# The second top layer of a recommendation tower, computed with its features on partitions

## The chip, the cores and the metric

The kernel runs on the eight cores of one Trainium2 chip. Each core computes 64 of the 512 samples and writes its own 64 output values; the cores don't talk to each other. The metric is device time in microseconds (us) of the slowest core.

## The reference

Sixty-four embedding tables are read by `ids`, so that each sample has 64 fields of 16 numbers. Three layers of a compressed interaction network follow, and then a small network of three matrix products on top (shapes for all 512 samples):

```python
e = stack([tbl_f[ids[:, f]] for f in range(64)], axis=1)     # 512 x 64 x 16
h = e
for W in (W0, W1, W2):                                       # 128 features each
    h = einsum('bid,bjd,ijn->bnd', e, h, W)
    outs.append(h)
z = sum(concatenate(outs, axis=1), axis=-1)                  # 512 x 384
h = concatenate([z, dense_ctx], axis=1)                      # 512 x 400
h = maximum(h @ W_top1 + b_top1, 0)                          # 400 -> 512
h = maximum(h @ W_top2 + b_top2, 0)                          # 512 -> 256
y = h @ W_top3                                               # 256 -> 1
```

## The kernel before

A core holds its 64 samples x 16 dimensions as 1024 columns in two chunks of 512. Each engine has its own list of instructions, written out by hand in the order in which that engine runs them; semaphores tie the lists together. A function `place` is walked over 2 x 64 places on all engines: at each place TensorE fills one bank of `tps` with a product of the second interaction layer, and ScalarE or VectorE scales it out. Work of other stages is put in at numbered places. So nearly all of the time goes to the walk; the top network comes after it.

What follows the walk is one thread of steps. TensorE runs some matmuls to stay busy (`keep_warm`), adds the z1 part of the first top layer (`add_part(m, 0)`), forms the last sums g, adds the z2 part, waits for the two copies of g (ScalarE's and VectorE's `store_g`), computes z3 in 64 products with w2, turns z3 by one product with `halves`, and adds the z3 part. A product in float32 shows as two matmul records and two weight-load records. The first top layer has its features on partitions: four blocks of 128 features x 64 samples, in the four banks of `tps`. ScalarE takes each block out with a Relu and the bias as a column (L747), into `hid1`.

The second top layer has the samples on partitions (64) and its 256 features along the row, in the bank `acc`. Its bias goes in first, as a product of a row of ones with the bias row `bt2` (L923 and L924), between the z2 part and z3; the four products with `hid1` as weights come at the end (L946 to L949). VectorE then does the Relu and the multiplication with the last layer's weights, which lie there as 64 equal rows `wt3`, in one instruction (L623), and sums along the row (L625) to `y_out`, one value on each of 64 partitions. SyncE (SP) issues the store of `y_out` (L406) and waits for it; that wait is its last act.

SP issues the loads of the top weights (`top_loaded`, L390 to L399) and behind them the four loads of w2 (L403), when the buffers they go to are free, which is about 70 us ahead of the end. All matmuls show under L752, the helper `mm`.

Of the kernel before, what the change touches and what calls it, by code (L numbers as in the profile page):

```python
# [20 lines left out]
ALU = mybir.AluOpType  # L21
ACT = mybir.ActivationFunctionType
AX_X = mybir.AxisListType.X

CORES = 8
P = 128
FIELDS, DIM, BATCH = 64, 16, 512 // CORES
# [7 lines left out]
HIDDEN1, HIDDEN2, DENSE = 512, 256, 16  # L35
# [106 lines left out]
def build(nc, ins, out):  # L142
    with ExitStack() as ctx:
        def sb(name, shape, dt=F32):
            return ctx.enter_context(nc.sbuf_tensor(f"{name}_sb", shape, dt))
# [4 lines left out]
        def here():  # L150
            return -(-nc.sbuf_base // 32) * 32

        def psum(name, shape):
            return ctx.enter_context(nc.psum_tensor(name, shape, F32))

        def sem(name):
            return ctx.enter_context(nc.semaphore(name))
# [5 lines left out]
        ident = sb("ident", [P, P])  # L163
        mask = sb("mask", [P, HALF_B])
        mask8 = sb("mask8", [P, SUB_B])
        ones = sb("ones", [1, BATCH])
        w1_at = here()
        w1 = sb("w1", [P, FIELDS * NF])

# [40 lines left out]
        top = roll[:].rearrange("p r n -> p (r n)")  # L210
        wt1 = top[:, 0:3 * HIDDEN1].rearrange("p (k n) -> p k n", k=3)
        wt1_dense = top[0:DENSE, 1536:1536 + HIDDEN1]
        wt2 = top[:, 2048:2048 + 4 * HIDDEN2].rearrange("p (k n) -> p k n", k=4)
        dense = top[0:DENSE, 3072:3072 + BATCH]
        wt3 = top[0:BATCH, 3200:3200 + HIDDEN2]
        bt2 = top[0:1, 3456:3456 + HIDDEN2]
        bt1 = top[:, 3712:3716]
        y_flat = y[:].rearrange("p r n -> p (r n)")
        hid1 = y_flat[:, 0:4 * BATCH].rearrange("p (m n) -> p m n", m=4)
        hid2 = y_flat[0:BATCH, 512:512 + HIDDEN2]  # L220
        y_out = y_flat[0:BATCH, 1024:1025]
        z3_rows = y_flat[:, 1536:1536 + NF]

        acc = psum("acc", [P, CH])
# [3 lines left out]
        g_bank = psum("g_bank", [P, CH])  # L228
        side = psum("side", [P, CH])
# [3 lines left out]
        z2_ps = side[:, CH - BATCH:CH]  # L233
        z3_ps = xx_ps[:, 0:NF]
        z3_turned = xx_ps[:, 2 * NF:2 * NF + BATCH]
        hid2_ps = acc[0:BATCH, 0:HIDDEN2]

        ids_loaded = sem("ids_loaded")
        ident_loaded = sem("ident_loaded")
        masks_loaded = sem("masks_loaded")  # L240
        ones_ready = sem("ones_ready")
        w0_loaded = sem("w0_loaded")
        w0_back_loaded = sem("w0_back_loaded")
        w0_summed = sem("w0_summed")
# [7 lines left out]
        top_loaded = sem("top_loaded")  # L252
# [46 lines left out]
        hid1_done = sem("hid1_done")  # L299
        hid1_copied = sem("hid1_copied")  # L300
        hid2_done = sem("hid2_done")
        weighted = sem("weighted")
        y_ready = sem("y_ready")
        y_stored = sem("y_stored")

# [10 lines left out]
        def ring_place(unit, g, size):  # L316
            return (GROUPS * unit + g) % size
# [20 lines left out]
        @block.sync  # L338
        def _(sp):
            def load_w1(k):  # L340
                sp.dma_start(w1[:, w1_parts[k]], ins["w1_rows"][:, w1_parts[k]]).then_inc(w1_loaded[k], 16)  # L341

            def store_copies(x, step_rows, fields_a_step, stored):
                for at in range(0, COPIES, FIELDS):
                    fields = min(FIELDS, COPIES - at)
                    dst = x[at:at + fields, :].rearrange("(s f) (b d) -> (f b) s d", f=fields_a_step, d=DIM)
                    sp.dma_start(dst, step_rows[:, 0:fields // fields_a_step, :]).then_inc(stored, 16)

            def load_xx(x, cols):
                for v, turns in enumerate(TURNS):  # L350
                    for u, turn in enumerate(turns):
                        sp.dma_start(xx[u * FIELDS:(u + 1) * FIELDS, v, cols], x[turn:turn + FIELDS, :]).then_inc(xx_loaded, 16)  # L352

            def load_roll(unit, x, g):
                slot = ring_place(unit, g, ROLL)

                if GROUPS * unit + g >= ROLL:
                    sp.wait_ge(prod_ready, GROUPS * unit + g - ROLL + 1)
                first, height = (LAST_TURN, FIELDS) if g == WHOLE else (FIRST_TURN + g, P)
                sp.dma_start(roll[0:height, slot, UNIT_COLS[unit]], x[first:first + height, :]).then_inc(roll_loaded[slot], 16)  # L360

            sp.dma_start(ids[:], ins["row_ids"]).then_inc(ids_loaded, 16)

            sp.wait_ge(rows_known, 1)
            for k in range(W1_SOON):
                load_w1(k)

            sp.wait_ge(first_gathered, 16 * FIRST_STEPS)
            for k in range(W1_SOON, W1_PARTS):
                load_w1(k)  # L370

            sp.wait_ge(late_gathered, 16 * LATE_STEPS)
            store_copies(x_late, rows[:, 0:LATE_STEPS, :], LATE_F, x_late_stored)
            sp.wait_ge(x_late_stored, 48)
            load_xx(x_late, LATE)
            for g in range(GROUPS):
                load_roll(0, x_late, g)

            sp.wait_ge(next_gathered, 16 * NEXT_STEPS)
            store_copies(x_next, rows[:, LATE_STEPS:, :], NEXT_F, x_next_stored)  # L380
            sp.wait_ge(x_next_stored, 48)

            sp.wait_ge(first_prod_ready, GROUPS)
            sp.wait_ge(xcol_filled, 1)
            sp.wait_ge(xx_copied, 1)
            load_xx(x_next, ALL)
            for g in range(GROUPS):
                load_roll(1, x_next, g)


            sp.wait_ge(prod_ready, 2 * GROUPS)
            for dst, src in (
                (wt1, ins["W_top1"][0:3 * P, :].rearrange("(k p) n -> p k n", p=P)),
                (wt1_dense, ins["W_top1"][3 * P:3 * P + DENSE, :]),
                (wt2, ins["W_top2"].rearrange("(k p) n -> p k n", p=P)),
                (dense, ins["dense_rows"]), (wt3, ins["w_top3_rows"]),
                (bt1, ins["b_top1_cols"]), (bt2, ins["b_top2_row"]),
            ):
                sp.dma_start(dst, src).then_inc(top_loaded, 16)  # L399

            sp.wait_ge(prod_used, 2 * GROUPS)
            for k in range(W2_PARTS):
                part = slice(k * W2_F, (k + 1) * W2_F)  # L403
                sp.dma_start(w2[:, part], ins["w2_rows"][:, part, :]).then_inc(w2_loaded[k], 16)
            sp.wait_ge(y_ready, 1)
            sp.dma_start(out, y_out).then_inc(y_stored, 16)  # L406
            sp.wait_ge(y_stored, 16)

        @block.gpsimd
        def _(pool):  # L410
# [40 lines left out]
                pool.wait_ge(y_step, done)  # L451
                pool.tensor_tensor(h2t[:, s, :], ysum[:, s % 2, 0:NF], ysum[:, s % 2, NF:2 * NF], ALU.add).then_inc(h2t_ready, 1)

            pool.memset(ones[:], 1.0).then_inc(ones_ready, 1)
            pool.wait_ge(ids_loaded, 16)
            pool.tensor_tensor(rows_of[:], ids[:, 0, :], ids[:, 1, :], ALU.add).then_inc(rows_known, 1)
            pool.wait_ge(rows_known, 1)
# [24 lines left out]
        def _(dve):  # L482
# [97 lines left out]
            for v, turns in enumerate(TURNS):  # L580
                for u, turn in enumerate(turns):
                    done = dve.tensor_copy(xpair[:, :, v, u, :], xturn[:, :, turn:turn + FIELDS])
# [35 lines left out]
            finish_sub(SUBS - 1)  # L618
            store_g(SUBS - 1)

            dve.wait_ge(hid2_done, 1)
            dve.wait_ge(top_loaded, 16 * 7)
            dve.scalar_tensor_tensor(hid2, hid2_ps, 0.0, wt3, ALU.max, ALU.mult).then_inc(weighted, 1)  # L623
            dve.wait_ge(weighted, 1)
            dve.tensor_reduce(y_out, hid2, AX_X, ALU.add).then_inc(y_ready, 1)  # L625

        @block.scalar
        def _(act):
# [116 lines left out]
            for m in range(4):  # L745
                act.wait_ge(hid1_done, m + 1)
                act.activation(hid1[:, m, :], tps[:, m, 0:BATCH], ACT.Relu, bias=bt1[:, m:m + 1]).then_inc(hid1_copied, 1)  # L747

        @block.tensor
        def _(pe):  # L750
            def mm(out_, weights, moving, start=False, stop=False):
                return pe.matmul(out_, weights, moving, start=start, stop=stop, skip_group_check=True)  # L752
# [108 lines left out]
            for v in range(2):  # L861
                for s in range(HALF_SUB):
                    done = pe.transpose(xx_half[:, v, s * P:(s + 1) * P], xpair[:, s, v].rearrange("p u f -> p (u f)"), ident[:])
# [35 lines left out]
            def add_part(m, part):  # L899
                if part == 3:  # L900
                    return mm(tps[:, m, 0:BATCH], wt1_dense[:, m * P:(m + 1) * P], dense)
                return mm(tps[:, m, 0:BATCH], wt1[:, part, m * P:(m + 1) * P], z[:, part, :], start=part == 0, stop=part == 2)
# [17 lines left out]
            pe.wait_ge(z2_copied, 1)  # L920
            for m in range(4):
                add_part(m, 1)
            pe.wait_ge(ones_ready, 1)  # L923
            mm(hid2_ps, ones[:], bt2, start=True)  # L924

            pe.wait_ge(g_first_half, SUBS)
            pe.wait_ge(g_last_half, SUBS)
            for k in range(W2_PARTS):
                pe.wait_ge(w2_loaded[k], 16)
                for i in range(k * W2_F, (k + 1) * W2_F):  # L930
                    side_of = slice(i % 2 * BATCH, (i % 2 + 1) * BATCH)
                    done = mm(z3_ps[side_of, :], gsum[:, i, :], w2[:, i, :], start=i < 2, stop=i >= FIELDS - 2)
# [10 lines left out]
            pe.wait_ge(z3_copied, 1)  # L943
            for m in range(4):
                add_part(m, 2).then_inc(hid1_done, 1)
            for k in range(4):  # L946
                pe.wait_ge(hid1_copied, k + 1)
                done = mm(hid2_ps, hid1[:, k, :], wt2[:, k, :], stop=k == 3)
            done.then_inc(hid2_done, 1)  # L949


# [56 lines left out]
```

## Time and profile before

| | us |
|---|---|
| three timed runs | 196.6, 197.41 (median), 199.07 |
| the profiled execution, whole | 195.47 |
| its span, slowest core (core 2) | 193.6 |
| its spans, all cores | 188.6 to 193.6 |

The profile is one execution, taken on its slowest core. Times in it are in us from the start of the span, unless marked ns. PE is TensorE's matmuls, PEld its weight loads, DVE VectorE, ACT ScalarE, POOL GpSimd, and SPq the issuing of transfers on SyncE. Of TensorE, VectorE, ScalarE and GpSimd, busy shares of the span are 84%, 64%, 51% and 66%; what ends the span is told by the chain of waits, not by these.

### The profile page before, as it was taken

Reading aid. Unit: us, or ns where it says so; the run is one execution under the profiler, and the core shown is the slowest. Engines: PE = TensorE matmul, PEld = TensorE weight load, DVE = VectorE, ACT = ScalarE, POOL = GpSimd, SP = SyncE. Lnnn points to the kernel's source line nnn. Section 1 sums busy time; section 2 is a strip of 40 time slices with the busy share of each in tenths; the row PEclk is TensorE's granted clock in tenths of the full one; section 3 lists DMA queues with packets and bytes.
Section 4 is the critical chain, followed back from the end, with each engine's and each line's share of the span. In section 5 each row is a group of like instructions: output and inputs, shape, how many; then the busy total and the mean of one; then the engine's idle time right before and its main releaser. Section 6 shows DMA issues by size and latency. Waiting matters only on the chain.

```text
span 193.6 us, 2625 instructions; the slowest of 8 cores (188.6 to 193.6 us)
## 1 busy us (share of the span) xinstructions
PE 163.4 (84%) x767; PEld 123.2 (64%) x767; DVE 124.3 (64%) x322; ACT 98.9 (51%) x308; POOL 127.1 (66%) x112
## 2 busy tenths in 40 slices
PE   0074798986998799999999999999898998999930
PEld 0031685855886467676676688787685785889810
DVE  0006786857896148999799488578889889830010
ACT  0205157838385246637626578777576774710200
POOL 3778878889998947972694569787588587720000
PEclk9998599999998659988899999888999999999995
DMA  5991896481006479100000599920000000000000
GB/s 102 285 263 46 220 310 154 54 219 48 2 3 59 46 239 244 56 0 0 0 2 0 161 250 300 333 120 0 3 2 2 0 0 0 0 3 3 0 0 0
DMA packets 16031, 17.08 MB, mean 88 GB/s; under 512 B 9729, under 2 KB 12354, under 8 KB 15378
## 3 DMA queue, kind: packets, MB, share of 16 engines
q1 hardware_dynamic: 14050, 14.46, 27.2%
q10 hardware_dynamic: 944, 2.20, 4.2%
q0 software_dynamic: 1024, 0.26, 1.9%
q8 instruction: 6, 0.10, 0.2%
q14 instruction: 7, 0.06, 0.1%
HBM read 16.43 MB, written 0.49 MB: 87 GB/s over the span
## 4 chain that ended last, share of the span: by engine, by line
PE 63%; DVE 10%; issue 9%; DMA 5%; POOL 5%; SPq 4%; ACT 1%
PE tps L752 43%; PE acc L752 12%; PE xx_ps L752 4%; POOL xa_sb L412 3%; DVE parts_sb L569 3%; PE g_bank L752 3%; DMA xa_sb<-tables,rows_of_sb 2%; DVE h2t_sb L546 2%; SPq L341 2%; DVE prod_sb L490 2%; DVE ysum_sb L543 2%; DMA xx_sb<-x_late 1%; PE side L752 1%; DMA ids_sb<-row_ids 1%; SPq L352 1%
## 5 line engine op out<-in xcount | busy, mean ns | idle before, releaser
L671 ACT ACTIVATE y_sb<-tps,xcol_sb 128x128 f32<-128x128 f32 x260 | 73.2, 378 | 46.2 <-PE tps L752 46.0
L437 POOL TENSOR_TENSOR ysum_sb<-ysum_sb,y_sb 128x512 f32<-128x512 f32 x49 | 64.6, 1318 | 26.5 <-ACT y_sb L671 22.8
L569 DVE SCALAR_TENSOR_TENSOR parts_sb<-tps,xcol_sb,parts_sb 128x128 f32<-128x128 f32 x236 | 66.0, 340 | 24.7 <-PE tps L752 22.3
L752 PE MATMUL tps<-w_hi_sb,h_hi_sb 128*128 128x512 f32 x128 | 57.0, 446 | 2.6 <-ACT y_sb L671 1.9
L752 PE MATMUL tps<-w_hi_sb,h_lo_sb 128*128 128x512 f32 x128 | 52.6, 411 | 0.0
L752 PE MATMUL tps<-w_lo_sb,h_hi_sb 128*128 128x512 f32 x128 | 52.6, 411 | 0.0
L752 PEld LDWEIGHTS tps<-w_hi_sb,h_hi_sb 128*128 128x128 f32 x128 | 25.6, 200 | 13.8 <-issue 7.6
L412 POOL DMA_INDIRECT rows_sb<-tables,rows_of_sb x24 | 28.2, 1175 | 6.6 <-issue 5.8
L752 PEld LDWEIGHTS tps<-w_hi_sb,h_lo_sb 128*128 128x128 f32 x128 | 25.6, 200 | 6.0 <-DVE h_lo_sb L524 0.2
L752 PEld LDWEIGHTS tps<-w_lo_sb,h_hi_sb 128*128 128x128 f32 x128 | 25.6, 200 | 5.9 <-issue 1.1
L752 PE MATMUL acc<-prod_sb,w_sb 128*128 128x256 f32 (+1 forms) x80 | 25.8, 453 | 0.2 <-DVE prod_sb L490 0.2
L752 PEld LDWEIGHTS acc<-prod_sb,w_sb 128*128 128x128 f32 x80 | 15.8, 204 | 4.9 <-issue 2.2
L684 ACT ACTIVATE w_hi_sb<-w_sb 128x1024 fp32r<-128x1024 f32 x8 | 8.5, 1058 | 12.7 <-DMA w_sb<-w_rows 12.1
L752 PE MATMUL tps<-w_back_sb,ident_sb 128*128 128x512 f32 x6 | 4.8, 963 | 10.7 <-DMA w_back_sb<-w_back 10.7
L434 POOL TENSOR_TENSOR ysum_sb<-y_sb 128x512 f32<-128x512 f32 x8 | 10.8, 1351 | 3.3 <-ACT y_sb L671 3.3
L574 DVE TENSOR_TENSOR w_sb<-w_sb,w_back_sb 128x1920 f32<-128x1920 f32 x1 | 2.2, 2157 | 16.0 <-DMA w_end_sb<-w_end 16.0
L490 DVE TENSOR_TENSOR prod_sb<-roll_sb,xx_sb 128x1024 f32<-128x1024 f32 x8 | 11.0, 1378 | 0.0
L530 DVE TENSOR_TENSOR w_lo_sb<-w_sb,w_hi_sb 128x1024 fp32r<-128x1024 f32 x8 | 9.7, 1213 | 1.2 <-ACT w_hi_sb L684 1.2
L752 PEld LDWEIGHTS tps<-w_back_sb,ident_sb 128*128 128x128 f32 x6 | 1.8, 328 | 12.8 <-issue 12.8
L412 POOL DMA_INDIRECT xa_sb<-tables,rows_of_sb x8 | 7.7, 964 | 2.4 <-issue 2.1
L623 DVE SCALAR_TENSOR_TENSOR y_sb<-acc,roll_sb 64x256 f32<-64x256 f32 x1 | 0.4, 416 | 12.5 <-PE acc L752 12.5
L440 POOL TENSOR_TENSOR ysum_sb<-ysum_sb 128x256 f32<-128x256 f32 x8 | 7.7, 956 | 0.6
(83 smaller groups left out, 155.2 us busy)
## 6 DMA issues: line engine op xcount, KB each, us to landing
w_sb<-w_rows SPq DMA_DIRECT2D x8, 512.0 KB, 6.8
w_sb<-w_rows SPq DMA_DIRECT2D x4, 1024.0 KB, 12.1
roll_sb<-x_next SPq DMA_DIRECT2D x8, 256.0 KB
w_sb<-w_tiles ACTq DMA_DIRECT2D x2, 512.0 KB
w_back_sb<-w_back ACTq DMA_DIRECT2D x1, 1024.0 KB, 8.9
roll_sb<-x_late SPq DMA_DIRECT2D x8, 128.0 KB
roll_sb<-W_top SPq DMA_DIRECT2D x1, 768.0 KB
xx_sb<-x_next SPq DMA_DIRECT2D x4, 128.0 KB
```

What stands on the lines that cost most here:

```text
L341: sp.dma_start(w1[:, w1_parts[k]], ins["w1_rows"][:, w1_parts[k]]).then_inc(w1_loaded[k], 16)
L412: pool.indirect_dma_start(dst, None, ins["tables"], bass.IndirectOffsetOnAxis(ap=rows_of[:, step:step + 1].bitcast(U32), axis=0)).then_inc ...
L434: pool.tensor_tensor(total, y[:, (number - 1) % Y_RING], y[:, number % Y_RING], ALU.add).then_inc(y_step, 1)
L437: pool.tensor_tensor(total, total, y[:, number % Y_RING], ALU.add).then_inc(y_step, 1)
L440: pool.tensor_tensor(total[:, 0:HALF], total[:, 0:HALF], total[:, HALF:CH], ALU.add).then_inc(y_step, 1)
L490: dve.tensor_tensor(prod[:, slot, :, cols], both, x, ALU.mult).then_inc(ready, 1)
L530: dve.tensor_tensor(w1_lo[:, w1_parts[k]], w1[:, w1_parts[k]], w1_hi[:, w1_parts[k]].bitcast(F32), ALU.subtract).then_inc(w1_lo_ready, 1)
L543: dve.tensor_tensor(ysum[:, s % 2, 0:HALF], ysum[:, s % 2, 0:HALF], parts[:, s % 2].rearrange("p u n -> p (u n)"), ALU.add).then_inc(joine ...
L569: dve.scalar_tensor_tensor(part, bank, scale, part, ALU.mult, ALU.add).then_inc(d_done, 1)
L671: done = act.activation(y[:, number % Y_RING, u * NF:(u + 1) * NF], tps[:, p % RING, u * NF:(u + 1) * NF], ACT.Copy, scale=xcol[:, t, s % ...
L684: act.activation(w1_hi[:, w1_parts[k]], w1[:, w1_parts[k]], ACT.Copy).then_inc(w1_hi_ready, 1)
L752: return pe.matmul(out_, weights, moving, start=start, stop=stop, skip_group_check=True)
```

## The change

The second top layer is computed the other way round: the weights `wt2` are the stationary side and `hid1` the moving one, in two halves of 128 features x 64 samples, each with four products. The first half goes to `acc`, the second to `g_bank`. Its bias is loaded as two columns, and ScalarE adds it in a Relu for each half (as for the first layer). The last layer becomes a matmul too: two products with one column of weights each, into one partition of `side`. VectorE copies the resulting row of 64 values out, and it is stored as one row. The product with the ones, the ones, VectorE's two instructions and the repeated rows of weights go away.

```diff
-        wt3 = top[0:BATCH, 3200:3200 + HIDDEN2]
-        bt2 = top[0:1, 3456:3456 + HIDDEN2]
+        wt3 = top[:, 3200:3202]
+        bt2 = top[:, 3204:3206]
...
-        hid2 = y_flat[0:BATCH, 512:512 + HIDDEN2]
-        y_out = y_flat[0:BATCH, 1024:1025]
+        hid2 = y_flat[:, 512:512 + 2 * BATCH].rearrange("p (m n) -> p m n", m=2)
+        y_out = y_flat[0:1, 1024:1024 + BATCH]
...
-        hid2_ps = acc[0:BATCH, 0:HIDDEN2]
+        hid2_ps = (acc[:, 0:BATCH], g_bank[:, 0:BATCH])
+        y_ps = side[0:1, 0:BATCH]
...
-                (dense, ins["dense_rows"]), (wt3, ins["w_top3_rows"]),
-                (bt1, ins["b_top1_cols"]), (bt2, ins["b_top2_row"]),
+                (dense, ins["dense_rows"]), (wt3, ins["w_top3_cols"]),
+                (bt1, ins["b_top1_cols"]), (bt2, ins["b_top2_cols"]),
...
             sp.wait_ge(y_ready, 1)
-            sp.dma_start(out, y_out).then_inc(y_stored, 16)
+            sp.dma_start(out.rearrange("b o -> o b"), y_out).then_inc(y_stored, 16)
             sp.wait_ge(y_stored, 16)
...
-            pool.memset(ones[:], 1.0).then_inc(ones_ready, 1)
...
-            dve.wait_ge(hid2_done, 1)
-            dve.wait_ge(top_loaded, 16 * 7)
-            dve.scalar_tensor_tensor(hid2, hid2_ps, 0.0, wt3, ALU.max, ALU.mult).then_inc(weighted, 1)
-            dve.wait_ge(weighted, 1)
-            dve.tensor_reduce(y_out, hid2, AX_X, ALU.add).then_inc(y_ready, 1)
+            dve.wait_ge(y_filled, 1)
+            dve.tensor_copy(y_out, y_ps).then_inc(y_ready, 1)
...
+            for m in range(2):
+                act.wait_ge(hid2_done, m + 1)
+                act.activation(hid2[:, m, :], hid2_ps[m], ACT.Relu, bias=bt2[:, m:m + 1]).then_inc(hid2_copied, 1)
...
-            pe.wait_ge(ones_ready, 1)
-            mm(hid2_ps, ones[:], bt2, start=True)
-
...
-            for k in range(4):
-                pe.wait_ge(hid1_copied, k + 1)
-                done = mm(hid2_ps, hid1[:, k, :], wt2[:, k, :], stop=k == 3)
-            done.then_inc(hid2_done, 1)
+            for m in range(2):
+                for k in range(4):
+                    pe.wait_ge(hid1_copied, k + 1)
+                    done = mm(hid2_ps[m], wt2[:, k, m * P:(m + 1) * P], hid1[:, k, :], start=k == 0, stop=k == 3)
+                done.then_inc(hid2_done, 1)
+            for m in range(2):
+                pe.wait_ge(hid2_copied, m + 1)
+                done = mm(y_ps, wt3[:, m:m + 1], hid2[:, m, :], start=m == 0, stop=m == 1)
+            done.then_inc(y_filled, 1)
```

## Rows read from the trace of the kernel before

**Rows 1.** Spans and mean granted TensorE clock, slowest core

```profile
core 2: 193.6 us, clock 0.915
```

**Rows 2.** Chain that ended last, its end: start, us, what

```profile
173.48 0.57 PE acc L752 x2
174.05 7.14 PE xx_ps L752 x128
...
182.14 1.62 PE tps L752 x12
183.76 1.89 PE acc L752 x8
...
185.66 0.43 DVE y_sb L623
...
186.11 0.41 DVE y_sb L625
```

**Rows 3.** Timeline, 171 to 187 us: start, us, engine, line, operation

```profile
171.85 0.23 ACT L738 ACTIVATE z_sb<-side 128x64 f32<-128x64 f32 x1 [3.54 <-PE side L752]
...
172.37 0.97 PEld L752 LDWEIGHTS tps<-z_sb,roll_sb 128*128 128x128 f32 x8 [0.33 <-ACT z_sb L738]
...
172.48 0.61 ACT L680 ACTIVATE gsum_sb<-g_bank 128x256 f32<-128x256 f32 x1 [0.40 <-PE xx_ps L752]
172.52 0.60 DVE L535 COPY gsum_sb<-xx_ps 128x256 f32<-128x256 f32 x1 [1.15 <-PE xx_ps L752]
...
181.70 0.43 PE L752 MATMUL xx_ps<-halves_sb,y_sb 128*128 128x64 f32 x2
...
182.65 0.97 PEld L752 LDWEIGHTS tps<-z_sb,roll_sb 128*128 128x128 f32 x8
...
183.18 0.93 ACT L747 ACTIVATE y_sb<-tps,roll_sb 128x64 f32<-128x64 f32 x4 [0.79 <-PE tps L752]
...
183.69 1.94 PE L752 MATMUL acc<-roll_sb,y_sb 128*64 128x256 f32 x8
...
186.55 0.52 SPq L406 DMA_DIRECT2D out<-y_sb  x1
```

**Rows 4.** DMA view of 187.6 to 188.6 us

```profile
DMA  0000032122110000000000000000000000000000
...
DMA packets 80, 0.00 MB, mean 0 GB/s; under 512 B 80, under 2 KB 80, under 8 KB 80
...
out<-y_sb SPq DMA_DIRECT2D x1, 0.2 KB, 6.7
```

**Rows 5.** DMA view of 59 to 69 us, and SP's timeline

```profile
GB/s 0 0 0 0 3 105 118 105 101 118 108 109 100 96 83 75 86 65 45 24 4 0 0 0 0 0 0 0 0 0 0 164 246 131 82 287 172 180 229 139
DMA packets 5416, 0.74 MB, mean 74 GB/s; under 512 B 5216, under 2 KB 5216, under 8 KB 5415
...
65.59 2.37 SPq L352 DMA_DIRECT2D xx_sb<-x_next  x4
```

**Rows 6.** By tile, roll_sb: duration in ns, min/median/max

```profile
L752 PEld LDWEIGHTS tps<-z_sb,roll_sb x24: 186/192/192, 170.3 to 183.4; 128*128 128x128 f32 x24
L752 PE MATMUL tps<-z_sb,roll_sb x24: 218/275/323, 170.5 to 183.5; 128*128 128x64 f32 x24
...
L747 ACT ACTIVATE y_sb<-tps,roll_sb x4: 307/314/316, 183.2 to 183.8; 128x64 f32<-128x64 f32 x4
```

**Rows 7.** VectorE's groups by shape: busy, mean ns of one

```profile
L582 DVE COPY xpair_sb<-xturn_sb 128x128 f32<-128x128 f32 x4 | 0.6, 211 | 0.0
```

**Rows 8.** DMA views of 105 to 127 and 127 to 186 us

```profile
DMA packets 1762, 5.47 MB, mean 249 GB/s; under 512 B 291, under 2 KB 868, under 8 KB 1268
...
DMA packets 39, 0.23 MB, mean 4 GB/s; under 512 B 14, under 2 KB 14, under 8 KB 14
```

**Rows 9.** DMA issues: KB each, us to landing

```profile
ids_sb<-row_ids SPq DMA_DIRECT2D x1, 32.0 KB, 2.4
```

**Rows 10.** Window: busy of PE, PEld, DVE, ACT, POOL; granted clock; DMA share

```profile
171.40:186.60 15.20, 14.23 (x171) 12.03 (x170) 1.42 (x3) 2.26 (x8) 0.00 (x0) 1.00 0.01 2
```

More of the change, by code:

```diff
@@ L165, in build @@
         mask8 = sb("mask8", [P, SUB_B])
-        ones = sb("ones", [1, BATCH])
         w1_at = here()
@@ L240, in build @@
         masks_loaded = sem("masks_loaded")
-        ones_ready = sem("ones_ready")
         w0_loaded = sem("w0_loaded")
@@ L301, in build @@
         hid2_done = sem("hid2_done")
-        weighted = sem("weighted")
+        hid2_copied = sem("hid2_copied")
+        y_filled = sem("y_filled")
         y_ready = sem("y_ready")
@@ L974 @@
     shared["w2_rows"] = np.ascontiguousarray(f["L0_rec_W2"].reshape(FIELDS, NF, NF).transpose(1, 0, 2))
-    shared["w_top3_rows"] = np.ascontiguousarray(np.repeat(f["W_top3"].T, BATCH, axis=0))
+    shared["w_top3_cols"] = np.ascontiguousarray(f["W_top3"].reshape(2, P).T)
     shared["b_top1_cols"] = np.ascontiguousarray(f["b_top1"].reshape(4, P).T)
-    shared["b_top2_row"] = np.ascontiguousarray(f["b_top2"].reshape(1, HIDDEN2))
+    shared["b_top2_cols"] = np.ascontiguousarray(f["b_top2"].reshape(2, P).T)
     shared["identity"] = np.eye(P, dtype=np.float32)
```

## Prediction

> **What bounds the kernel now.** I read the cores first: core 2 is the slowest, and its span of 193.6 us is what the profiled execution shows [rows 1]. That execution took 195.47 us as a whole, so 1.87 us lie around the span. Then the chain of work that ended last, in order of time [rows 2]. The reader is to see that from 173 us on there is only one thread of work: 128 matmuls of z3 (7.14 us), twelve short ones, the eight records of the second top layer (1.89 us), two VectorE instructions (0.43 and 0.41 us), and nothing after 186.52 us. But the span ends at 193.6. The last 7 us belong to no engine; they are the store of the output. The timeline [rows 3] has it issued at 186.55. The DMA view of 187.6 to 188.6 us, in slices of 0.025 us, [rows 4] says when its bytes move: 80 packets (64 values and, by subtraction, 16 completions), all between 187.73 and 187.90. Yet the issue lands only 6.7 us after it began, at 193.25. So of the store 1.18 us is before the first packet, 0.17 us is packets, and 5.35 us pass between the last packet and the last completion. That stretch is the largest thing the change touches.
>
> Is it a delay that every store to DRAM has? The stores of x_next give the nearest row [rows 5]: over 5,000 packets, nearly all under 512 B, in slices of 0.25 us that end at about 64.25, and the next DMA on the same queue, which waits for their landing, is issued at 65.59. So at most 1.34 us follow the last of thousands of 64-byte writes, against 5.35 us behind 64 writes of 4 bytes. What differs is that the 64 small ones all go to one strip of 256 bytes. I read the gap as the writes being completed one after the other: 5.35 us / 64 = 84 ns each (worked out, not seen).
>
> The Trainium skill, "DMA: Bandwidth & Descriptors", section on the anatomy of one DMA, puts the fixed cost of a transfer at about 2.0 us, most of it the receipt of the write, and calls it constant; the 6.7 us of [rows 4] doesn't agree. By that page a one-run store would land after an estimated 2.0 us.
>
> **The change part by part.**
>
> *The ones matmul goes.* The bias was put into hid2_ps by one matmul of two records between the z2 part of the first top layer and z3; it holds the chain for 0.57 us [rows 2]. What is late next? z3 also waits for both copies of g. ScalarE's ends at 172.48 + 0.61 = 173.09, VectorE's at 172.52 + 0.60 = 173.12; TensorE followed a ScalarE copy by 0.29 us in the same stretch (172.08 to 172.37) [rows 3], so the waits end by about 173.41. The last z2 record ends at 173.48 on the chain. The whole 0.57 us is gained, 0.50 at the least. GpSimd's memset of the ones stood ahead of a wait for the ids and gave nothing back.
>
> *The second layer turned.* Before: 4 products with 256 moving columns, 8 records in 1.94 us [rows 3]. After: 2 halves x 4 products with 128 columns of weights and 64 moving columns, 16 records. That shape stands in the trace: the last part of the first layer, 8 records of weight loading in 0.97 us, each 0.19, so one every (0.97 - 0.19) / 7 = 0.111 us; matmul records last 0.22 to 0.32 [rows 6]. 15 x 0.111 + 0.32 = 1.99 us: +0.05. That a record streams a quarter of the columns buys nothing, because the weight loads set the pace. The first half is also paced by ScalarE, whose four hid1 copies start every 0.21 us (four in 0.93, 0.31 each) [rows 3, 6] against 0.22 us for a product of two records; no loss.
>
> *The end of the chain.* Removed: from the last product (185.63) to the DMA issue (186.55), 0.92 us: 0.43 + 0.41 on VectorE and the steps between. Added, after the second half's last product: to ScalarE 0.03; the Relu of 128x64 with a bias column 0.31 [rows 6]; to TensorE 0.29; the closing product of two records, 0.43 by the nearest row, the turned z3 of 128x64 [rows 3], a little less with one column of weights (lower end 0.2); to VectorE 0.03; a copy of 1x64 out of PSUM, 0.2 by the 128x128 copy [rows 7] (upper end 0.4, the old reduction); to the queue 0.03. Sum 1.32, so +0.40 (0.1 to 0.6). The Relu of the first half and its closing product lie under the second half's products: done at 184.6 + 0.2 + 0.03 + 0.31 + 0.29, about 185.4, before TensorE comes free at 185.65. If they didn't, it would cost 0.3. ScalarE, VectorE and TensorE have nothing else queued behind the new waits, and the output queue only its last wait.
>
> *The loads.* The weights of the last layer come as 128 runs of 8 bytes in place of 64 of 1 KB, and the bias as 128 runs of 8 bytes in place of one of 1 KB. They stand on SP's queue ahead of the four loads of w2, so a longer issue would hold these up; w2 is all in within some 2 us after 127 (39 packets in 59 us) [rows 8], and is first used at 174. Price nothing, with 45 us of cover.
>
> *The store.* One row of 64 values, one run of 256 bytes. That a row on one partition goes as one packet shows at the load of the old bias row (1x256): between 105 and 186 us 291 + 14 = 305 packets are under 512 B [rows 8]; the dense rows (16) and the first bias (128) make 144, and the completions are 10 transfers x 16 + 1 = 161 if the row goes on one engine as one packet. It comes out exactly. So: 1.18 us to the packet, some 0.05 for it, then a completion. Ends: 0.1 us (one write at 84 ns) and 1.34 us [rows 5], so landing after 1.35 to 2.6 us; the ids, a load at an idle time, landed after 2.4 [rows 9], inside. I take 1.9, between the two as neither store resembles it more. Gain 4.8 us (4.1 to 5.35).
>
> **Sum.** -0.57 + 0.05 + 0.40 - 4.8 = -4.9 us; ends -5.8 and -3.8. On the profiled execution: 195.47 - 4.9 = 190.6. That execution is below all three timed ones (196.6 to 199.07); off the median it is 192.5, off the lowest 191.7. I give 192.0.
>
> **The rivals.**
>
> *The completion is a fixed price.* What takes 5.35 us is then the waking of a queue that had waited 72 us and more, or the end of the program, and not the 64 writes. Then -0.57 + 0.05 + 0.40 = -0.1: 197.3. For it: no row shows the single writes land. Against: [rows 5], and the packets of [rows 4] started within 1.2 us, as on an awake queue.
>
> *The row is cut in shares.* Sixteen shares of 16 bytes, one for each engine, each completed in turn: 16 x 84 ns = 1.3 us more, a gain of 3.6: 193.8. Against: the count of [rows 8], which has no room for 15 more packets and 15 more completions.
>
> The same page of the Trainium skill, section on why a DMA increments its semaphore by 16, says that the number of engines is the largest up to 16 that divides the slowest dimension that isn't 1, and that a contiguous row can be split so that it sprays; by that this rival would hold. No row of the trace shows a row split so.
>
> *The change doesn't do what it says.* If the turned view of the output were still walked value by value, 64 writes remain: 197.3 as in the first rival, with the relay in place. Both sides are contiguous rows, as in the load that went as one packet; 2%.
>
> *Slower: TensorE's clock.* The granted clock is 1.00 from 171.4 to 186.6 us [rows 10], that is 2.4 GHz, with TensorE busy 14.23 of 15.20 us. Without the ones matmul and with a wait for ScalarE before the closing product, the engine has a little more pause. If the clock fell to 1.2 GHz ahead of z3, its 7.14 us double, and so do the 3.5 us of products behind it: +10.6 - 4.9 = +5.7, about 203. It decides only if the fall comes before z3; a fall in the relay costs at most 0.4. The pause ahead of z3 stays near nothing (waits end at 173.41, the engine is free at 173.48).
>
> **How the numbers follow.** Forecast 0.80, fixed completion 0.10, shares 0.06, not as it says 0.02, slower clock 0.02. The range takes the ends of the sum: 195.47 - 5.8 = 189.7 below, and the median less 3.8, 193.6, above, drawn out to 194.2 to take in the shares. A measurement of this kernel tells about 2% from no change, that is 3.9 us: the forecast's end of -3.8 and the shares (3.6) fall short of it, so faster by over 2% has 0.78, within 2% 0.19, slower 0.03.
>
> **What would show each step.** The store's landing should fall from 6.7 to between 1.4 and 2.6 us, with one value packet in place of 64; z3 should start 0.5 to 0.57 us sooner after the z2 part; the second layer should take 1.9 to 2.1 us in 16 records; from its last record to the DMA issue 1.0 to 1.5 us should pass. A landing that stays above 6 us overturns the forecast; one of about 3 us with 16 packets is the shares; a granted clock under 1.00 between 171 and 186 us is the last rival.

## The result, and the profile after

The changed kernel takes 191.36 us (median of four runs, 190.55 to 194.07), against 197.33 us before in the same session: a ratio of 0.969, with a 95% interval of 0.964 to 0.974. That is 5.97 us, of 5.1 to 7.1 by the interval. The profiled execution took 191.67 us, on a slowest core (core 7) of 189.8 us.

The chain that ended last, at its end (start, us, what), answers to [rows 2]:

```profile
174.81 1.03 PE tps L751 x8
175.85 7.14 PE xx_ps L751 x128
...
183.94 1.62 PE tps L751 x12
185.55 0.90 PE acc L751 x8
186.45 0.91 PE g_bank L751 x8
187.36 0.02 issue
187.38 0.32 ACT y_sb L746
187.71 0.04 issue
187.75 0.29 PE side L751 x2
188.04 0.02 issue
188.06 0.21 DVE y_sb L621
```

z3 now starts at 175.85, right after the last z2 record (174.81 + 1.03); before, 0.57 us of the ones product lay between. Both halves of the second layer together take 1.81 us on the chain, against 1.89. From the last product (187.36) to the store's issue at 188.30 it is 0.94 us, against 0.92.

The timeline of the same core, in the stretch of [rows 3] that matters:

```profile
183.03 0.28 ACT L737 ACTIVATE y_sb<-xx_ps 128x128 f32<-128x128 f32 x1 [7.58 <-PE xx_ps L751]
...
187.38 0.32 ACT L746 ACTIVATE y_sb<-g_bank,roll_sb 128x64 f32<-128x64 f32 x1 [0.58 <-PE g_bank L751]
187.75 0.09 PEld L751 LDWEIGHTS side<-y_sb,roll_sb 128*1 128x1 f32 x2 [0.39 <-ACT y_sb L746]
187.75 0.27 PE L751 MATMUL side<-y_sb,roll_sb 128*1 128x64 f32 x2 [0.20 <-ACT y_sb L746]
188.06 0.21 DVE L621 COPY y_sb<-side 1x64 f32<-1x64 f32 x1 [12.58 <-PE side L751]
188.30 0.30 SPq L406 DMA_DIRECT2D out<-y_sb  x1
```

The store is issued at 188.30 and the span ends at 189.8, 1.5 us later; before it was 7.05 us (186.55 to 193.6). The DMA view of 188.3 to 189.8 us (slices of 0.0375 us) answers to [rows 4], and the waits of SP's queue say how long it then stood:

```profile
GB/s 0 0 0 0 0 0 0 0 0 0 0 0 0 0 0 0 0 0 0 0 0 7 0 0 0 0 0 0 0 0 0 0 0 0 0 0 0 0 0 0
DMA packets 2, 0.00 MB, mean 0 GB/s; under 512 B 2, under 2 KB 2, under 8 KB 2
```

```profile
SPq L143 <- DMA out<-y_sb: 0.8, 1, 0.8
```

One packet of values and one completion, in place of 64 and 16, moved 0.8 us after the issue. The wait ended about 0.30 + 0.8 = 1.1 us after the issue began; the old store landed after 6.7.

So on this core the parts are: the store 7.05 - 1.5 = 5.5 us, the ones 0.57, the rest of the tail almost nothing (from the z3 copy's start to the issue 188.30 - 183.03 = 5.27 us, against 5.32 before). Together 6.1, near the 5.97 measured. The two profiled executions differ by less (195.47 to 191.67). On this core z3 starts at 175.85, against 174.05 before, although the ones product is gone, so some 2.4 us were lost ahead of the change. The likely reason is a long stretch of low clock early on this core, which the row of the page shows (40 slices of the span, tenths of full speed; the three fives). That it alone makes the 2.4 us isn't shown, as the kernel before also ran below full clock in places.

```profile
PEclk9997599555699999999999999999999999999999
```

But the tail isn't the same on all cores. On five of the eight (0, 2, 3, 4 and 6) the granted clock fell within the second layer. Core 3 shows it in the table by windows (us from the start, length, busy us of PE, PEld, DVE, ACT, POOL, then the clock):

```profile
180.00:182.00 2.00, 2.00 (x19) 1.93 (x18) 0.00 (x0) 0.93 (x4) 0.00 (x0) 1.00 0.00 0
182.00:184.90 2.90, 2.48 (x14) 1.79 (x13) 0.21 (x1) 0.63 (x2) 0.00 (x0) 0.51 0.00 0
```

and in its chain:

```profile
181.26 0.90 PE acc L751 x8
182.16 1.67 PE g_bank L751 x8
```

The second half of the layer takes 1.67 us there and 0.91 on core 7. On these five cores 6.1 to 6.5 us pass between the z3 copy and the issue, in place of 5.27. What TensorE did just before doesn't tell the cores apart: on core 7, whose clock stayed up, the matching two microseconds have the same busy times.

```profile
184.30:186.30 2.00, 2.00 (x19) 1.93 (x18) 0.00 (x0) 0.93 (x4) 0.00 (x0) 1.00 0.00 0
```

In the profile before, the clock fell on no core between the end of z3 and the layer's last product. But on core 5 it fell at the start of z3 and stayed at 1.2 GHz for about 3.4 us, so that z3 took 8.87 us there, against 7.21 on the other seven cores (the table by windows, then the timeline):

```profile
171.00:174.50 3.50, 3.50 (x35) 3.50 (x36) 0.00 (x0) 0.00 (x0) 0.00 (x0) 0.51 0.00 0
```

```profile
170.98 8.87 PE L752 MATMUL xx_ps<-w_sb,gsum_sb 128*64 128x128 f32 x128
```

### The profile page after: what moved, and what is told of

Same layout as the page of the kernel before. It is cut to its first block, busy times and chain, and to the rows that moved or that the text cites. A ratio compares the mean times of both kernels' runs of the same rounds, so it can differ in the third digit from the quotient of the medians.

```text
span 189.8 us, 2644 instructions; the slowest of 8 cores (182.8 to 189.8 us)
## 1 busy us (share of the span) xinstructions
PE 159.5 (84%) x777; PEld 120.4 (63%) x777; DVE 125.2 (66%) x321; ACT 99.3 (52%) x310; POOL 126.8 (67%) x111
## 4 chain that ended last, share of the span: by engine, by line
PE 65%; DVE 16%; issue 8%; DMA 5%; ACT 3%; another core or an unknown queue 1%; ACTq 1%; DVEq 0%
PE tps L751 41%; PE acc L751 14%; DMA w_end_sb<-w_end 5%; PE xx_ps L751 4%; DVE prod_sb L489 4%; DVE parts_sb L568 3%; PE g_bank L751 3%; DVE h2t_sb L545 2%; DVE lo_sb L517 2%; DVE ysum_sb L542 2%; ACT hi_sb L636 2%; PE side L751 1%; DVE w_lo_sb L529 1%; DVE w_sb L573 1%; PE tps L794 1%
## 5 line engine op out<-in xcount | busy, mean ns | idle before, releaser
L437 POOL TENSOR_TENSOR ysum_sb<-ysum_sb,y_sb 128x512 f32<-128x512 f32 x49 | 65.9, 1346 | 21.6 <-ACT y_sb L667 17.3
L751 PE MATMUL tps<-w_hi_sb,h_hi_sb 128*128 128x512 f32 x128 | 55.7, 435 | 0.5 <-ACT h_hi_sb L703 0.5
L751 PE MATMUL tps<-w_lo_sb,h_hi_sb 128*128 128x512 f32 x128 | 51.4, 402 | 0.0
L751 PE MATMUL tps<-w_hi_sb,h_lo_sb 128*128 128x512 f32 x128 | 51.4, 401 | 0.0
L751 PEld LDWEIGHTS tps<-w_hi_sb,h_hi_sb 128*128 128x128 f32 x128 | 24.7, 193 | 10.8 <-issue 3.1
L412 POOL DMA_INDIRECT rows_sb<-tables,rows_of_sb x24 | 27.0, 1126 | 5.9 <-issue 5.1
L751 PEld LDWEIGHTS tps<-w_lo_sb,h_hi_sb 128*128 128x128 f32 x128 | 24.7, 193 | 5.9 <-issue 1.0
L751 PEld LDWEIGHTS tps<-w_hi_sb,h_lo_sb 128*128 128x128 f32 x128 | 24.6, 192 | 5.9
L751 PEld LDWEIGHTS acc<-prod_sb,w_sb 128*128 128x128 f32 x80 | 15.4, 203 | 15.9 <-issue 10.7
L434 POOL TENSOR_TENSOR ysum_sb<-y_sb 128x512 f32<-128x512 f32 x8 | 11.4, 1425 | 12.3 <-ACT y_sb L667 12.3
L489 DVE TENSOR_TENSOR prod_sb<-tps,xx_sb 128x512 f32<-128x512 f32 x8 | 5.3, 688 | 12.9 <-issue 8.7
```

The costliest lines, as they stand in the source:

```text
L412: pool.indirect_dma_start(dst, None, ins["tables"], bass.IndirectOffsetOnAxis(ap=rows_of[:, step:step + 1].bitcast(U32), axis=0)).then_inc ...
L434: pool.tensor_tensor(total, y[:, (number - 1) % Y_RING], y[:, number % Y_RING], ALU.add).then_inc(y_step, 1)
L437: pool.tensor_tensor(total, total, y[:, number % Y_RING], ALU.add).then_inc(y_step, 1)
L489: dve.tensor_tensor(prod[:, slot, :, cols], both, x, ALU.mult).then_inc(ready, 1)
```

## The experiments

Four things were to be settled: that the store's row is the gain, what made 64 small writes slow, whether the row would be cut in shares, and why the clock fell.

**The store alone, on the kernel before** (`row_in_before`). Layer, ones and VectorE's instructions stay; the column is turned by one product with the identity.

```diff
             dve.tensor_reduce(y_out, hid2, AX_X, ALU.add).then_inc(y_ready, 1)
+            dve.wait_ge(y_turned, 1)
+            dve.tensor_copy(y_row, row_ps).then_inc(row_ready, 1)
...
+            pe.wait_ge(y_ready, 1)
+            mm(row_ps, y_out, ident[0:BATCH, 0:BATCH], True, True).then_inc(y_turned, 1)
...
-            sp.wait_ge(y_ready, 1)
-            sp.dma_start(out, y_out).then_inc(y_stored, 16)
+            sp.wait_ge(row_ready, 1)
+            sp.dma_start(out.rearrange("b o -> o b"), y_row).then_inc(y_stored, 16)
```

> The kernel before with one part alone: its column of 64 values is turned into a row by one more product with the identity and one more copy, and stored as one run of 256 bytes. If the gain is the store's, the stretch from the store's issue to the end of the span falls from about 7.0 us (before) to 1.5 (as in the changed kernel), the turning costs some 0.6 us (a closing product of 0.27 and a copy of 0.21, with steps of 0.03 to 0.05), and the time falls by 4.9 us, a ratio near 0.975. If the gain comes from the turned layer and the ones that went, this kernel is about 0.6 us slower than before. Its second layer still streams 256 columns a record, so TensorE's granted clock should not fall before the layer's last product on any core, as it does on five cores of the changed kernel; if the fall is chance, some cores show it here too.

Measured: median 190.93 us of four runs (187.51 to 200.34), against 197.65. These runs scatter too much for a ratio with an interval, and too much to tell their 6.7 us from the expected 4.9; the profile carries the verdict. Timeline of its slowest core (core 6, span 189.0):

```profile
186.49 0.41 DVE L629 TENSOR_REDUCE y_sb<-y_sb 64x1 f32<-64x256 f32 x1
186.96 0.08 PEld L758 LDWEIGHTS side<-ident_sb,y_sb 64*1 64x1 f32 x2 [1.41 <-DVE y_sb L629]
186.96 0.27 PE L758 MATMUL side<-ident_sb,y_sb 64*1 64x64 f32 x2 [0.95 <-DVE y_sb L629]
187.26 0.21 DVE L631 COPY y_sb<-side 1x64 f32<-1x64 f32 x1 [0.36 <-PE side L758]
187.50 0.26 SPq L410 DMA_DIRECT2D out<-y_sb  x1
```

The turning costs 0.60 us (186.90 to 187.50) and the end comes 1.5 us after the issue, on all eight cores. So the store's gain needs nothing else of the change. No core's clock fell between the end of z3 and the last product. On core 0 it fell at the start of z3, which then took 8.88 us; the expectation, no fall before the last product on any core, missed that one.

**The row as 64 runs again, on the changed kernel** (`runs_in_after`).

```diff
-        y_out = y_flat[0:1, 1024:1024 + BATCH]
+        y_out = y_flat[0:1, 1024:1024 + 2 * BATCH].rearrange("p (n u) -> p n u", u=2)[:, :, 0:1]
```

> The changed kernel, its row stored as 64 runs of 4 bytes from the one partition (every second element of a buffer). If 64 writes into one strip of 256 bytes are the price, wherever they come from, the end goes back to about 7 us after the issue and the time to some 5.5 us above the changed kernel, about 197. If the old store was slow for its 64 source partitions, the end stays near 1.5 to 2 us after the issue and the time near 191.4.

Measured: median 197.17 us of ten runs, ratio to before 0.994 (0.989 to 0.999). From the issue to the end of the span it is 7.7 to 9.7 us over the cores (on the slowest, 184.15 to 193.6):

```profile
184.15 0.59 SPq L406 DMA_DIRECT2D out<-y_sb  x1
```

The turned layer with the old kind of store gains almost nothing. As this store took longer than the old one (9.4 us on the slowest core, against 7.05, where about 7 was expected), the run doesn't price the turned layer by itself. It isn't the 64 source partitions that are slow: the runs are.

**Stores at other distances** (`spacings_in_before`, `closer_in_before`). The same 64 values go to scratch memory ahead of the real store, each store waited for.

```diff
+            for step, spot in spots.items():      # 4096, 512, 64, 4 bytes; then 32, 16, 8
+                sp.dma_start(spot[:, 0:1], y_out, allow_slow_non_contiguous=True).then_inc(tried[step], 16)
+                sp.wait_ge(tried[step], 16)
```

> The kernel before with four more stores ahead of the last, each of the same 64 values from 64 partitions to scratch memory, one after the other: values 4096, 512, 64 and 4 bytes apart. If writes that share a strip are completed one after the other, the stores at 4096 and 512 bytes apart land within 1.4 to 2.6 us and the one at 4 bytes apart after 6.7 us; 64 bytes apart lies with the first if the strip is 64 bytes wide, between them if it is wider. If every write of 4 bytes has a price of 84 ns, all four land after 6 to 7 us; if the store of the end of a program is slow as such, all of these land early, the one at 4 bytes apart too.

> The kernel before with three more stores ahead of the last, of the same 64 values from 64 partitions to scratch memory, 32, 16 and 8 bytes apart. At 64 bytes apart and more such a store took 1.67 us to the next issue, at 4 bytes apart 7 to 13 us. If the unit that can take only one such write at a time is 64 bytes wide, 32 apart (two in a unit) is already slower than 1.67; if it is 32 wide, 16 apart is the first that is slower; if the price went by the whole strip of 256 bytes, 32 apart (8 in a strip) would be slower by some 0.6 us, 16 apart by 1.3 and 8 apart by 2.7.

Measured: the time to the next issue is the price of a store. Core 2 of the first, its SP timeline, for 4096, 512, 64 and 4 bytes, and then the real one:

```profile
181.53 0.48 SPq L412 DMA_DIRECT2D apart<-y_sb  x1
...
183.21 0.46 SPq L412 DMA_DIRECT2D apart<-y_sb  x1
...
184.90 0.45 SPq L412 DMA_DIRECT2D apart<-y_sb  x1
...
186.55 0.45 SPq L412 DMA_DIRECT2D apart<-y_sb  x1
...
194.16 0.49 SPq L414 DMA_DIRECT2D out<-y_sb  x1
```

1.68, 1.69 and 1.65 us at 64 bytes apart and more, 7.61 at 4. Core 0 of the second, for 32, 16 and 8 bytes:

```profile
182.84 0.48 SPq L412 DMA_DIRECT2D apart<-y_sb  x1
...
184.51 0.46 SPq L412 DMA_DIRECT2D apart<-y_sb  x1
...
186.20 0.45 SPq L412 DMA_DIRECT2D apart<-y_sb  x1
...
189.94 0.49 SPq L414 DMA_DIRECT2D out<-y_sb  x1
```

1.67, 1.69 and 3.74 us. So neither each write of 4 bytes has a price, nor the end of a program, nor does the price go by a strip of 64 bytes or more: down to 16 bytes apart a store is as fast as at 4096. It is slow at 8 bytes and at 4.

Some cores show longer times. In the first run core 1 waited 7.65 us for its store at 4096 bytes and 5.91 at 64, and the store at 4 bytes took 13.1 us on cores 3, 5 and 6, against 7 to 7.6 on the rest. In the second run cores 1 and 4 waited 3.3 and 7.06 us at 32 bytes, and cores 3 and 6 waited 2.8 and 2.2 us at 16 and 6.7 and 6.0 at 8, against 3.0 to 3.8 at 8 on the rest. In both runs these are exactly one core of each of the pairs 0 and 1, 2 and 3, 4 and 5, 6 and 7. So a slow store of the other core of the pair may have held them up; that wasn't tried by itself.

**Shares of the row** (`shares_in_after`). 256 bytes of one partition go to a strip of their own in 64, 16, 4 runs and 1, on the changed kernel.

```diff
+                src = y_flat[0:1, 1024:1024 + 2 * BATCH].rearrange("p (r n) -> p r n", r=runs)[:, :, 0:n]
+                sp.dma_start(spot.rearrange("p (r n) -> p r n", r=runs), src, allow_slow_non_contiguous=True).then_inc(tried[runs], 16)
+                sp.wait_ge(tried[runs], 16)
```

> The changed kernel with four more stores ahead of the last, each of 256 bytes from the one partition to a strip of scratch memory of its own, one after the other: in 64, 16, 4 and 1 runs. If the price is 84 ns for each write into the strip, they land about 6.7, 2.8, 1.8 and 1.5 us after their issues. If what counts is the number of engines that take part and not of writes, 64 and 16 runs land alike.

Measured on core 2, in this order, and the real store last:

```profile
184.84 0.56 SPq L414 DMA_DIRECT2D in<-y_sb  x1
...
200.77 0.51 SPq L414 DMA_DIRECT2D in<-y_sb  x1
...
202.47 0.66 SPq L414 DMA_DIRECT2D in<-y_sb  x1
...
204.13 0.25 SPq L414 DMA_DIRECT2D in<-y_sb  x1
...
205.22 0.25 SPq L416 DMA_DIRECT2D out<-y_sb  x1
```

15.9 us for 64 runs (8.0 on the quickest core), 1.70 for 16, 1.66 for 4, 1.09 for one. Cores 1, 5 and 6 show the same picture, with 12.1 to 16.8 us for 64 runs. On cores 0, 3, 4 and 7 the 64 runs took 8.0 to 9.5 us, but the 4 runs took 7.9 to 8.9, as here on core 0 (the issue of the 4 runs, then the next one):

```profile
192.11 0.66 SPq L414 DMA_DIRECT2D in<-y_sb  x1
...
200.85 0.25 SPq L414 DMA_DIRECT2D in<-y_sb  x1
```

Again one core of each pair is of the one kind and one of the other. Only the 16 runs (1.7) and the one run (1.1 to 1.2) were quick on all eight cores. The 16 runs of 16 bytes lie in one strip of 256 bytes and cost no more than the quick 4 runs. My 84 ns for each write into the strip falls: it would have made them 2.8 us. With the distances this reads as a unit of 16 bytes, in which a second write has to wait for the first; that reading fits the quickest times of all these stores. It doesn't explain the long ones, such as 8 us for 4 runs of 64 bytes, and a price for two writes in a unit (about 2 us) and for four (about 6) isn't in proportion. How it comes about stays open.

**The clock: the same kernel again, twice the columns, the ones put back** (`after_again`, `twice_in_after`, `twice_b`, `twice_c`, `ones_back_in_after`, `after_third`).

```diff
# twice_in_after, twice_b, twice_c (one kernel)
-                    done = mm(hid2_ps[m], wt2[:, k, m * P:(m + 1) * P], hid1[:, k, :], start=k == 0, stop=k == 3)
+                    twice = hid1[:, k, :].rearrange("p (o n) -> p o n", o=1).to_broadcast([P, 2, BATCH])
+                    done = mm(hid2_wide[m], wt2[:, k, m * P:(m + 1) * P], twice, start=k == 0, stop=k == 3)
# ones_back_in_after
+            pe.wait_ge(ones_ready, 1)
+            mm(acc[0:BATCH, HIDDEN2:], ones[:], top[0:1, 0:HIDDEN2], True, True)
```

> The changed kernel as it is, once more, beside the next one on the same chip. Of its first profile and of two with its layer and other stores, 8 of 24 cores had TensorE's granted clock fall before the last product, at a cost of about 1.2 us on such a core; about one core in three is expected here.

> The changed kernel with each moving column of the second layer streamed twice (128 columns a record in place of 64, into 128 columns of the bank, of which the second 64 aren't read). The records keep their pace, set by the weight loads (0.111 us), within 0.1 us for the layer. If the clock falls because the turned layer gives TensorE too little to stream, as against 256 columns a record before, the fall before the last product goes from one core in three to none, and the stretch from the first dense product after z3 to the store's issue is 5.4 us on every core in place of 5.4 or 6.6. If the fall has to do with the ones that went or with chance, one core in three still shows it. In time the gain is at most 1.2 us of 191, 0.6%, likely half of it, since only the slowest core counts.

> The changed kernel with a product of the old shape (two records, one row of weights, 256 columns) put back between the z2 part and z3, its result unused. z3 starts 0.57 us later after the z2 part, as before the change. If the ones that went let the clock fall, no core shows a fall before the last product; if it is the layer's shape, about one in three does.

> The whole change once more, beside the row store alone: faster than that by up to 1.2 us. For the clock, 12 of 40 cores of the profiles with the turned layer at 64 columns a record had an early fall, and 1 of 32 with the old layer.

> The changed kernel with each moving column of the second layer streamed twice, a second profile: if the early fall of the clock comes from too little streaming in the layer, again no core has it; by the rate of the turned layer at 64 columns (12 of 40) two or three cores do.

> The same kernel, a third profile, for 24 cores in all: no early fall if the layer's streaming is the cause, about seven in 24 if it isn't.

Measured: cores whose clock fell between the first dense product after z3 and the last product. Turned layer, 64 columns a record: 5, 0, 3, 0, 4 and 2 of 8 (after, runs, shares, again, ones back, third), 14 of 48 in all. Old layer, 256 columns: 0, 0, 0, 1 and 1 of 8 (before, spacings, row, closer, row again), 2 of 40. Turned layer with each column twice: 0 of 24. Falls at the start of z3 aren't in these counts; they came on 3 of the 40 cores with the old layer (before, row, row again) and on none of the other 72. The layer at twice the columns, core 2 of `twice_in_after`:

```profile
182.28 0.97 PEld L752 LDWEIGHTS acc<-y_sb,roll_sb 128*128 128x128 f32 x8
182.32 1.12 PE L752 MATMUL acc<-y_sb,roll_sb 128*128 128x128 f32 x8
183.17 0.97 PEld L752 LDWEIGHTS g_bank<-y_sb,roll_sb 128*128 128x128 f32 x8
```

The pace is the same 0.97 us for eight weight loads; from the z3 copy to the issue it is 5.32 us on all 24 cores, against 5.27 or 5.6 to 6.5 with 64 columns. The ones put back change nothing in it: four cores still fell, and z3 starts 0.57 us later (core 4, whose clock stayed up):

```profile
170.73 0.64 PE L754 MATMUL acc<-roll_sb,ones_sb 1*64 1x256 f32 x2
171.30 6.97 PEld L754 LDWEIGHTS xx_ps<-w_sb,gsum_sb 128*64 128x64 f32 x128 [0.39 <-issue]
```

So a fall within the layer came more often with the turned layer than with the old one, and with the columns doubled it wasn't seen. That the columns are the cause isn't shown. The cores of one run aren't independent, and two of the six profiles with 64 columns had no such fall either; one of them is `after_again`, for which one core in three was expected, beside the first doubled profile on the same chip. Why the clock fell stays open. In time it can't be told: 191.0 us (188.2 to 194.1) beside 190.31 for the changed kernel (187.1 to 193.4); the first has a ratio to before of 0.964 (0.949 to 0.980).

**The store alone beside the whole change** (`row_again`, `after_third`).

> The kernel before with the row store alone, beside the whole change on the same chip. From the profiles it should be the slower of the two by the ones product (0.57 us) and the longer end (5.89 us from the z3 copy to the store's issue, against 5.27): 1.2 us, 0.6%, less what the clock's early fall takes back from the changed kernel on the cores where it comes. Against the kernel before it should give nearly all of the gain: 4.9 us of 5.9.

Measured: 192.32 us (189.3 to 193.98) and 190.44 (187.2 to 197.4), beside 197.26 before; ratios to before 0.990 (0.972 to 1.008) and 0.964 (0.948 to 0.980). The order is the expected one, but the intervals overlap, so the 1.2 us between them rests on the profiles (0.57 for the ones, 5.89 against 5.27 us for the end). The slowest core of the first (core 2, 189.7 us) also had a fall at the start of z3, with 8.88 us for z3 in place of 7.21. No version was shown to beat the changed kernel.

## Why the prediction was right, point by point

The forecast was 192.0 us, in a range of 189.7 to 194.2; the time is 191.36, and the main reason held: the end of the kernel was the completion of 64 small writes, and one run takes it away. The closeness is in part luck. The terms added up to 4.9 us and the parts measured 6.1; the store, the end of the chain and the layer all erred the same way. What made up for part of it is that I took 192.0, which is 4.9 below 196.9, where the median before was 197.33. (The upper end of the sum, -3.8, comes out at -3.95 by its own terms; nothing hangs on it.)

- *The store.* Forecast a gain of 4.8 us (4.1 to 5.35), measured 5.5. The term was too small because the landing is 1.1 us, under my lower end of 1.35: I kept the old 1.18 us to the first packet, and the single packet moved 0.8 us after its issue. The Trainium skill, "DMA: Bandwidth & Descriptors", in its section on the anatomy of one DMA, has a fixed cost of about 2.0 us for a DMA issued from GpSimd. The stores here are issued from SyncE, which the prediction left out of account; this one took 1.1, and a store of 64 scattered values 1.7.
- *The mechanism behind it.* 84 ns for each write into the strip of 256 bytes was wrong; 16 runs of 16 bytes and writes 16 bytes apart cost no more than 4 runs or wider distances do. The forecast needed only that 64 single writes side by side are slow and one run isn't, but the rival "cut in shares" hung on the 84 ns: even cut into 16, the store would have lost some 0.6 us (1.70 against 1.09), not 1.3. It wasn't cut: two packets in all. By the same page of the Trainium skill, section on why a DMA increments its semaphore by 16, it could have been.
- *The ones.* -0.57, as forecast.
- *The second layer.* Forecast +0.05 us; 0.08 less on the chain where the clock stays up.
- *The end of the chain.* Forecast +0.40 (0.1 to 0.6); measured +0.02. Two steps were mis-sized. The 0.29 us from ScalarE to TensorE, read from [rows 3], was no step but TensorE still at its g products, through which the chain passes there; the real one is 0.04. And the closing product with one column of weights takes 0.27 to 0.29, not 0.43.
- *The clock.* Here a step of the prediction failed. My 0.02 stood for a fall just ahead of z3, which none of the 48 cores with the turned layer at 64 columns showed; for a later one I had priced only the relay, at most 0.4. It came in the layer itself, ahead of the relay, on 14 of the 48, and cost 0.3 to 1.3 us each. That the slowest core of the profiled execution (core 7) was spared it is luck too.
- *The fixed completion, and 64 writes left in place.* Both are excluded: `row_in_before` for the first, the packet count for the second.

## What to carry to other kernels

Look at what lies between the last engine's end and the span's end: a store of single values from many partitions can cost more there than the whole layer it stores (here 7.05 us against 1.9), and turning the values into one row by one small product and a copy cost 0.6 us. Where values must go out singly, look at their nearness in memory: the same 64 values took 1.67 us at 16 bytes apart and more. Where the matmuls were paced by their weight loads, streaming the moving columns a second time cost 0.05 us.

## What the runs showed of the hardware that was not expected

A store of 64 values of 4 bytes took 1.67 us to the next issue at 16 to 4096 bytes apart, 3.0 to 3.8 us at 8 and 7 to 8 at 4, on most cores. The Trainium skill, "DMA: Bandwidth & Descriptors", Specifications, has transfers under 512 bytes read, modified and written. All these writes are under 512 bytes, and only those that share 16 bytes were slow on every core; whether that reading and writing back is what they wait for, no run here shows.

The longer times came on one core of each pair of neighbours: up to 13.1 us at 4 bytes apart, and 8 to 9 us for 4 runs of 64 bytes, which took about 1.65 us on the other core of the pair.

The third finding is the clock. With the turned layer's 64 columns a record it fell to 1.2 GHz within the layer on 14 of 48 cores, and with the columns doubled it stayed at 2.4 GHz there on all 24. Ahead of the fall the weight loads ran without a pause (PEld busy 1.93 of 2.00 us on core 3), but so they did on core 7, where the clock stayed up.
